# The sums of operands on VectorE instead of GpSimd in the first phase of a cross-attention kernel, with x's normalising one unit further to the front

## The chip, the cores and the metric

The kernel runs on one core of a Trainium2 chip. The metric is the device time of one execution in microseconds (us). The core has a matrix engine (TensorE, PE in the rows), VectorE (DVE), ScalarE (ACT), GpSimd (POOL) and a queue that issues the transfers (SyncE, SP). SBUF is the memory on the core and PSUM the banks into which TensorE adds up.

## What is computed

The inputs are float32: x of 8 x 128 x 512 and a context of the same shape. The block is a cross-attention with 32 heads of 128 columns, and then a feed-forward part with eight adapters.

```
h = layernorm(x)
a = h * rsqrt(mean(h^2) + eps) * ln_weight
q, k, v = a @ w_q.T, ctx @ w_k.T, ctx @ w_v.T          # 32 heads of 128
p = softmax(q @ k.T + position_bias, where mask)        # not scaled
x = x + h + (p @ v) @ w_out.T
y = layernorm(x)
x = x + y + y @ W.T + b + adapters weighted by a softmax over 8
```

## The kernel before

**Products in parts.** Each large product of float32 operands is made of three products: an operand is split in a high part (a copy by ScalarE, rounded for TensorE) and a low part (what is left, subtracted by VectorE), and high x high, low x high and high x low are added in PSUM. On top of that each block of four quarters is multiplied with seven products instead of eight, as Strassen and Winograd do. For that, sums of quarters of both operands are needed beforehand (S1 to S4 of the weights, T1 to T4 of the other side), and sums of products behind. One product (`product(n, k)`, k in the order 1, 2, 6, 5, 7, 4, 3) is six matmuls of 512 columns: two halves of the inner dimension by three parts.

**Units.** The first phase is a stream of 33 units, `STREAM`. A unit K is one pair of heads of the keys, a unit V one block of a chunk of the values. A chunk is three K and four V units (units 7m to 7m+6), four chunks make units 0 to 27, and units 28 to 32 are further pairs; unit `Q0` = 32 is the first pair of the queries, so it needs the normalised x. The second phase runs over pairs of heads: the next unit of queries, scores, softmax, values and output product. Transposed probabilities go through HBM there.

**Order of the work.** Every engine has its instructions in a fixed order, written out by hand; they wait for each other by semaphores alone. In step n of the first phase, TensorE does products 4 and 3 of unit n and 1, 2, 6, 5, 7 of unit n+1 (`product`). Product 4 waits for `u3_out`, and product 3 for `c22_out`. ScalarE copies products 7, 1, 4 and 6 out of PSUM (`u3_copy`, `t1_copy`, `c21_copy`, `u2_copy`). VectorE adds the cells (`c22_sum`, `c11_sum`, `c12_sum`, lines 784, 776 and 792).

**What feeds a K unit.** `load_kraw` fetches a pair's weights. ScalarE makes the high parts of the three raw quarters and of the four sums (`raw_high`, `sum_high`), VectorE the low parts (`raw_low`, `sum_low`, lines 748 and 752). The four sums of 128x256 come from GpSimd (`pair_sums`, line 410), two steps ahead. `ksum` has one buffer, so the sums for the next pair wait for `k_sum_lo` of this one.

**What feeds the V units.** The seven operands of a chunk's weights lie in `wide_hi` and `wide_lo`. Their four sums of 128x1024 come from GpSimd (`wide_sums`, line 426), in two halves. The high and low parts are made in the steps that `wide_steps` gives. The sums T1 and T2 of the context are made by VectorE and T3 and T4 by GpSimd at the start (lines 455 and 458), and the same holds for x near the end (lines 480 and 482).

**x near the end.** Step 24 loads x. VectorE takes the statistics of a half of x at step 25 and of the other at 26 (`half_stats`), and GpSimd the inverse roots. The halves are normalised at steps 26 and 28 (`half_normed`); the second uses the same room as the first, so it waits for four transposes. TensorE turns x between products at steps 27 and 28 (`x_turned`), ScalarE copies it out (`x_evacuated`), and steps 29 to 31 make its high and low parts (`x_high`, `x_low`, `x_steps`).

In the rows, `L746` is the subtraction of every low part, `L547` every copy by ScalarE, `L408` every GpSimd operation, and `ps` is PSUM. `wide_sum` (the sums of context and value weights) has the name `resid` in them, since it lies in that tensor; the raw value weights and x lie in `room`, and the raw context in `stage`.

## Time and profile before

| | |
|---|---|
| three runs | 877.44 us median (875.19 to 879.57) |
| profiled execution: its own time | 878.07 us |
| profiled execution: span from first to last instruction | 876.2 us |
| busy: TensorE, weight loads, VectorE, ScalarE, GpSimd | 828.7, 699.9, 575.1, 387.3, 383.9 us |
| mean granted TensorE clock | 0.990 |

Busy time counts an engine's instructions. A matmul's end is modelled, so a busy TensorE is not one at its peak. In rows of the trace, the bracket at the end is the time for which the engine stood still before the instruction, and what released it.

### The profile page before, as it was taken

Reading aid. Unit: us, or ns where it says so; the run is one execution under the profiler, and the core shown is the slowest. Engines: PE = TensorE matmul, PEld = TensorE weight load, DVE = VectorE, ACT = ScalarE, POOL = GpSimd, SP = SyncE. Lnnn points to the kernel's source line nnn. Section 1 sums busy time; section 2 is a strip of 40 time slices with the busy share of each in tenths; the row PEclk is TensorE's granted clock in tenths of the full one; section 3 lists DMA queues with packets and bytes.
Section 4 is the critical chain, followed back from the end, with each engine's and each line's share of the span. In section 5 each row is a group of like instructions: output and inputs, shape, how many; then the busy total and the mean of one; then the engine's idle time right before and its main releaser. Section 6 shows DMA issues by size and latency. Waiting matters only on the chain.

```text
span 876.2 us, 12663 instructions
## 1 busy us (share of the span) xinstructions
PE 828.7 (95%) x4192; PEld 699.9 (80%) x4192; DVE 575.1 (66%) x902; ACT 387.3 (44%) x952; POOL 383.9 (44%) x331
## 2 busy tenths in 40 slices
PE   4699999999999988889999999999999999978998
PEld 3488788788788776778888888888888888867897
DVE  6852742742653647787776777767877677787564
ACT  4442533532542455555445455444455444551221
POOL 5922512512510417575655555555555555242121
PEclk9999999999999999999999999999999999998999
DMA  7236436446536423776666666666666655761001
GB/s 281 96 110 215 148 128 206 153 146 192 155 140 209 145 108 123 248 224 205 184 194 204 201 196 184 179 206 204 210 176 182 203 179 180 244 192 38 13 37 48
DMA packets 123038, 146.45 MB, mean 167 GB/s; under 512 B 10976, under 2 KB 78688, under 8 KB 122848
## 3 DMA queue, kind: packets, MB, share of 16 engines
q1 hardware_dynamic: 122976, 145.67, 53.4%
q8 instruction: 34, 0.56, 0.3%
q14 instruction: 28, 0.23, 0.1%
HBM read 93.19 MB, written 52.43 MB: 166 GB/s over the span
## 4 chain that ended last, share of the span: by engine, by line
PE 57%; DVE 4%; issue 1%; POOL 1%; ACT 1%; ACTq 0%; DVEq 0%; POOLq 0%
PE ps L1164 7%; PE ps L1166 7%; PE ps L1165 7%; PE ps L1146 6%; PE ps L1135 6%; PE ps L1085 6%; PE ps L1087 6%; PE ps L1086 6%; PE ps L1206 1%; PE ps L1208 1%; PE ps L1207 1%; PE ps L1245 1%; PE ps L1244 1%; PE ps L1243 1%; POOL ksum L408 1%
## 5 line engine op out<-in xcount | busy, mean ns | idle before, releaser
L547 ACT ACTIVATE part<-ps 128x512 f32<-128x512 f32 x144 | 86.2, 599 | 314.4 <-PE ps L1087 311.6
L408 POOL TENSOR_TENSOR probs<-probs,row_scale 128x512 f32<-128x512 f32 x64 | 66.7, 1042 | 192.7 <-DVE row_scale L948 192.6
L1085 PE MATMUL ps<-c_hi,kw_hi 128*128 128x512 f32 x224 | 90.9, 406 | 26.3 <-DVE kw_lo L746 15.3
L1164 PE MATMUL ps<-wo_hi,at_hi 128*128 128x512 f32 x256 | 103.4, 404 | 0.0
L1166 PE MATMUL ps<-wo_hi,at_lo 128*128 128x512 f32 x256 | 101.1, 395 | 0.0
L1165 PE MATMUL ps<-wo_lo,at_hi 128*128 128x512 f32 x256 | 100.4, 392 | 0.0
L683 ACT ACTIVATE probs<-probs,neg_max 128x128 f32<-128x128 f32 x256 | 99.6, 394 | 1.4 <-DVE neg_max L920 1.4
L881 DVE TENSOR_TENSOR resid<-ps,resid 128x512 f32<-128x512 f32 x128 | 85.1, 685 | 21.9 <-PE ps L1166 21.8
L1085 PE MATMUL ps<-wide_hi,kw_hi 128*128 128x512 f32 x224 | 96.7, 431 | 0.7 <-ACT part L547 0.7
L408 POOL TENSOR_TENSOR ksum<-kraw 128x256 f32<-128x256 f32 x64 | 53.0, 849 | 94.1 <-DVE kw_lo L746 91.0
L1086 PE MATMUL ps<-c_lo,kw_hi 128*128 128x512 f32 x224 | 88.8, 396 | 0.0
L1087 PE MATMUL ps<-c_hi,kw_lo 128*128 128x512 f32 x224 | 88.7, 396 | 0.0
L1085 PE MATMUL ps<-wide_hi,c_hi 128*128 128x512 f32 x224 | 87.3, 390 | 1.2 <-DVE stage L790 1.0
L1087 PE MATMUL ps<-wide_hi,kw_lo 128*128 128x512 f32 x224 | 87.9, 392 | 0.0
L1086 PE MATMUL ps<-wide_lo,kw_hi 128*128 128x512 f32 x224 | 87.5, 391 | 0.0
L1086 PE MATMUL ps<-wide_lo,c_hi 128*128 128x512 f32 x224 | 87.2, 389 | 0.0
L1087 PE MATMUL ps<-wide_hi,c_lo 128*128 128x512 f32 x224 | 87.1, 389 | 0.0
L790 DVE TENSOR_TENSOR stage<-ps,part 128x512 f32<-128x512 f32 x48 | 33.1, 690 | 74.4 <-ACT part L547 41.4
L1146 PEld LDWEIGHTS ps<-probs_t,room 128*128 128x128 f32 x512 | 67.1, 193 | 16.3 <-issue 12.0
L1146 PE MATMUL ps<-probs_t,room 128*128 128x128 f32 x512 | 68.6, 277 | 10.3 <-DVE at_lo L746 4.1
L408 POOL TENSOR_TENSOR bias_mask<-room,mask_neg 128x512 f32<-128x512 f32 x64 | 74.4, 1164 | 6.4 <-DMA room<-bias 6.4
L1085 PEld LDWEIGHTS ps<-c_hi,kw_hi 128*128 128x128 f32 x224 | 43.0, 192 | 40.5 <-issue 14.9
(119 smaller groups left out, 1755.6 us busy)
## 6 DMA issues: line engine op xcount, KB each, us to landing
kraw<-wqk SPq DMA_DIRECT2D x32, 512.0 KB, 4.2
k_room<-stage SPq DMA_DIRECT2D x64, 256.0 KB, 2.0
v_room<-stage SPq DMA_DIRECT2D x64, 256.0 KB, 2.4
room<-k_room SPq DMA_DIRECT2D x64, 256.0 KB, 2.9
room<-v_room SPq DMA_DIRECT2D x64, 256.0 KB, 3.8
turn_room<-blocks_t SPq DMA_DIRECT2D x256, 64.0 KB, 1.8
probs_t<-turn_room SPq DMA_DIRECT2D x64, 256.0 KB, 3.9
room<-wv SPq DMA_DIRECT2D x16, 512.0 KB, 6.2
```

The lines of the kernel that those rows point to most:

```text
L408: return nc.gpsimd.tensor_tensor(o, a, b, op)
L547: return nc.scalar.activation(o, i, ACT.Copy)
L683: e = nc.scalar.activation(probs[:, s % 2, i, :], probs[:, s % 2, i, :], ACT.Exp, bias=neg_max[:, s % 2, i:i + 1], accum_out=row_sum[:, s ...
L881: nc.vector.tensor_tensor(resid[:, b, :], ps_o[i][:, :], resid[:, b, :], ALU.add).then_inc(o_added, 1)
L1085: pe.matmul(o, lh, rh, start=first and h == 0, stop=False, skip_group_check=True)
L1086: pe.matmul(o, lh, rl, start=False, stop=False, skip_group_check=True)
L1087: m = pe.matmul(o, ll, rh, start=False, stop=last and h == 1, skip_group_check=True)
L1135: m = pe.matmul(ps_s[s % 2][:, ts], q[:, ts], k_in[:, s % 4, ts], start=True, stop=True)
L1146: m = pe.matmul(ps_pv[:, ts], v_in[:, s % 4, ts], turned[:, :, i, :], start=True, stop=True)
L1164: pe.matmul(ps_o[i][:, :], ah, wh, start=(h == 0), stop=False)
L1165: pe.matmul(ps_o[i][:, :], ah, wl, start=False, stop=False)
L1166: m = pe.matmul(ps_o[i][:, :], al, wh, start=False, stop=(h == 1))
```

## The change

In the first phase VectorE takes all sums of operands: `pair_sums` and `wide_sums` for pairs 0 to 17 and the four chunks, and T3 and T4 of context and x. GpSimd keeps the constants and the two inverse roots in that phase. One semaphore counts T1 to T4 (`c_summed`, `x_summed`) where there was one for each engine. Loading x, its statistics, normalising, transposes and copying out stand one step earlier; its high and low parts begin at step 28 and are spread over four steps; ScalarE makes them behind `u2_copy`. In the second phase nothing is changed.

```diff
         def x_steps(n):
-            return {29: (1, 2), 30: (6, 5, 7), 31: (4, 3)}.get(n, ())
+            return {28: (1, 2), 29: (6, 5), 30: (7, 4), 31: (3,)}.get(n, ())
...
-                if n == 24:
+                if n == 23:
                     sp.wait_ge(v_lo_done, 7 * CHUNKS)
...
-            sp.wait_ge(x_t_dve, 1)
+            sp.wait_ge(x_summed, 1)
...
-            sp.wait_ge(x_t_pool, 2)
+            sp.wait_ge(x_summed, 4)
...
-                if n in (27, 28):
+                for k in x_steps(n):
+                    x_high(k)
+                if n in (26, 27):
                     for c in range(3):
-                        x_evacuated(C * (n - 27) + c)
+                        x_evacuated(C * (n - 26) + c)
...
+            def pair_sums(w):
+                r = kraw[:, w % 2]
+                dve.wait_ge(kraw_in[w % 2], 16 * (w // 2 + 1))
+                if w > 0:
+                    dve.wait_ge(k_sum_lo, w)
+                tt(ksum[:, 0], r[:, 3], r[:, 2], ALU.add).then_inc(k_summed, 1)
+                tt(ksum[:, 2], r[:, 0], r[:, 3], ALU.subtract).then_inc(k_summed, 1)
+                dve.wait_ge(k_summed, 4 * w + 1)
+                tt(ksum[:, 1], ksum[:, 0], r[:, 0], ALU.subtract).then_inc(k_summed, 1)
+                dve.wait_ge(k_summed, 4 * w + 3)
+                tt(ksum[:, 3], r[:, 1], ksum[:, 1], ALU.subtract).then_inc(k_summed, 1)
...
             c_low(1)
             raw_low(0)
+            pair_sums(0)
             c_low(2)
...
             c11_sum(1)
+            pair_sums(1)
             c_low(7)
+            dve.wait_ge(c_summed, 2)
+            tt(wide_sum[:, 3], c_quarter[:, CB21], wide_sum[:, 1], ALU.subtract).then_inc(c_summed, 1)
+            sum_low(1)
             c_low(4)
             c_low(3)
-            sum_low(1)
+            pair_sums(2)
+            wide_sums(0, True)
             for n in range(Q0 + 1):
                 c22_sum(n)
...
                     raw_low(PREPARED[n + 2])
                     sum_low(PREPARED[n + 2])
+                if n + 3 in PREPARED and 2 < PREPARED[n + 3] <= LAST_EARLY:
+                    pair_sums(PREPARED[n + 3])
+                if n == 0:
+                    wide_sums(0, False)
+                if n % 7 == 4 and n // 7 + 1 < CHUNKS:
+                    wide_sums(n // 7 + 1, True)
+                if n % 7 == 5 and n // 7 + 1 < CHUNKS:
+                    wide_sums(n // 7 + 1, False)
...
+                if n == 24:
+                    half_stats(0)
                 if n == 25:
-                    half_stats(0)
-                if n == 26:
                     half_stats(1)
                     half_normed(0)
+                if n == 26:
+                    half_normed(1)
```

The order of instructions shows the move at three places. In it, `L746` before and `L694` after are the low parts, `L782` and `L730` the c11 sum, `L790` and `L738` the c22 sum, `L796` and `L744` the c12 sum, and `L773` the sums of operands on VectorE.

VectorE from the low part of T3 of the context to the keys' low parts of pair 2, before:

```order
L746 TENSOR_TENSOR c_lo<-resid,c_hi 128x1024 [waits c_hi_done] x2
L746 TENSOR_TENSOR c_lo<-stage,c_hi 128x1024 [waits c_hi_done]
L746 TENSOR_TENSOR kw_lo<-ksum,kw_hi 128x1024 [waits k_sum_hi]
L790 TENSOR_TENSOR stage<-ps,part 128x512 [waits c_t_pool,u3_out,p5_done]
L746 TENSOR_TENSOR wide_lo<-room,wide_hi 128x1024 [waits v_hi_done] x2
L796 TENSOR_TENSOR stage<-ps,part 128x512 [waits u2_out,p3_done]
L746 TENSOR_TENSOR kw_lo<-kraw,kw_hi 128x768 [waits k_raw_hi]
L746 TENSOR_TENSOR kw_lo<-ksum,kw_hi 128x1024 [waits k_sum_hi]
```

The same place after, from the low part of T3 to the c22 sum of unit 0:

```order
L694 TENSOR_TENSOR c_lo<-resid,c_hi 128x1024 [waits c_hi_done]
L773 TENSOR_TENSOR resid<-stage,resid 128x1024 [waits c_summed]
L694 TENSOR_TENSOR kw_lo<-ksum,kw_hi 128x1024 [waits k_sum_hi]
L694 TENSOR_TENSOR c_lo<-resid,c_hi 128x1024 [waits c_hi_done]
L694 TENSOR_TENSOR c_lo<-stage,c_hi 128x1024 [waits c_hi_done]
L773 TENSOR_TENSOR ksum<-kraw 128x256 [waits k_sum_lo,kraw_in0]
L773 TENSOR_TENSOR ksum<-kraw 128x256
L773 TENSOR_TENSOR ksum<-ksum,kraw 128x256 [waits k_summed]
L773 TENSOR_TENSOR ksum<-kraw,ksum 128x256 [waits k_summed]
L773 TENSOR_TENSOR resid<-room 128x1024 [waits vraw_in3,vraw_in2,c_lo_done,vraw_in1,vraw_in0]
L773 TENSOR_TENSOR resid<-resid,room 128x1024 [waits v_summed]
L738 TENSOR_TENSOR stage<-ps,part 128x512 [waits c_summed,u3_out,p5_done]
```

T4, the sums for pair 2 and the first two wide sums stand now between the c11 sum of unit 1 and the c22 sum of unit 0, and the low part of pair 1's sums has moved ahead of the last two low parts of the context. ScalarE's order at this place is the old one: T3, product 6, T4, B22 (`stage`), and then `kw_hi<-ksum` of pair 1.

VectorE in steps 5 and 6, from the c12 sum of unit 5 to the c11 sum of unit 7, before:

```order
L796 TENSOR_TENSOR stage<-ps,part 128x512 [waits spilled1_3,u2_out,p3_done]
L746 TENSOR_TENSOR kw_lo<-kraw,kw_hi 128x768 [waits k_raw_hi]
L746 TENSOR_TENSOR kw_lo<-ksum,kw_hi 128x1024 [waits k_sum_hi]
L790 TENSOR_TENSOR stage<-ps,part 128x512 [waits spilled0_2,u3_out,p5_done]
L746 TENSOR_TENSOR wide_lo<-room,wide_hi 128x1024 [waits v_hi_done] x2
L782 TENSOR_TENSOR stage<-ps,part 128x512 [waits spilled1_0,p2_done,t1_out]
```

The same place after:

```order
L744 TENSOR_TENSOR stage<-ps,part 128x512 [waits spilled1_3,u2_out,p3_done]
L694 TENSOR_TENSOR kw_lo<-kraw,kw_hi 128x768 [waits k_raw_hi]
L694 TENSOR_TENSOR kw_lo<-ksum,kw_hi 128x1024 [waits k_sum_hi]
L773 TENSOR_TENSOR ksum<-kraw 128x256 [waits k_sum_lo,kraw_in0]
L773 TENSOR_TENSOR ksum<-kraw 128x256
L773 TENSOR_TENSOR ksum<-ksum,kraw 128x256 [waits k_summed]
L773 TENSOR_TENSOR ksum<-kraw,ksum 128x256 [waits k_summed]
L773 TENSOR_TENSOR resid<-room 128x1024
L773 TENSOR_TENSOR resid<-room,resid 128x1024 [waits v_summed]
L738 TENSOR_TENSOR stage<-ps,part 128x512 [waits spilled0_2,u3_out,p5_done]
L694 TENSOR_TENSOR wide_lo<-room,wide_hi 128x1024 [waits v_hi_done] x2
L730 TENSOR_TENSOR stage<-ps,part 128x512 [waits spilled1_0,p2_done,t1_out]
```

Four small and two wide sums stand now between the keys' low parts and the c22 sum of unit 6. The same six stand there in each of the first three chunks.

ScalarE from the copy of product 6 of unit 31 to the copy of product 4 of unit 31, before:

```order
L547 ACTIVATE part<-ps 128x512 [waits c12_out,p6_done]
L547 ACTIVATE part<-ps 128x512 [waits c22_out,p7_done]
L547 ACTIVATE part<-ps 128x512 [waits c11_out,p1_done]
L547 ACTIVATE wide_hi<-room 128x1024 [waits x_t_pool]
L547 ACTIVATE wide_hi<-room 128x1024 [waits x_out]
L547 ACTIVATE stage<-ps 128x512 [waits spilled1_1,p4_done]
```

The same place after:

```order
L500 ACTIVATE part<-ps 128x512 [waits c12_out,p6_done]
L500 ACTIVATE wide_hi<-room 128x1024 [waits x_summed] x2
L500 ACTIVATE part<-ps 128x512 [waits c22_out,p7_done]
L500 ACTIVATE part<-ps 128x512 [waits c11_out,p1_done]
L500 ACTIVATE stage<-ps 128x512 [waits spilled1_1,p4_done]
```

The high part of x's T4 (`x_summed`) stands now ahead of the copy of product 7 of unit 31, where it stood behind that copy and the next.

## Rows read from the trace of the kernel before

**Rows 1.** The page, part 1: TensorE's busy us, share and instructions.

```profile
PE 828.7 (95%) x4192; PEld 699.9 (80%) x4192; DVE 575.1 (66%) x902; ACT 387.3 (44%) x952; POOL 383.9 (44%) x331
```

**Rows 2.** Stretches: start:end, length, busy us (instructions), clock, DMA share, GB/s.

```profile
0.00:50.00 50.00, 30.61 (x108) 22.59 (x109) 39.23 (x28) 22.92 (x28) 38.07 (x29) 0.93 0.48 180
...
312.00:356.00 44.00, 36.96 (x166) 29.22 (x165) 31.37 (x33) 23.45 (x32) 20.36 (x14) 1.00 0.40 135
```

**Rows 3.** Pair sums and their parts, to 356 us: duration min/median/max in ns.

```profile
L408 POOL TENSOR_TENSOR ksum<-kraw x36: 723/742/1774, 4.6 to 345.4; 128x256 f32<-128x256 f32 x36
...
L547 ACT ACTIVATE kw_hi<-ksum x18: 1040/1057/1063, 11.6 to 350.6; 128x1024 fp32r<-128x1024 f32 x18
...
L746 DVE TENSOR_TENSOR kw_lo<-ksum,kw_hi x18: 1211/1221/3402, 16.0 to 352.0; 128x1024 fp32r<-128x1024 f32 x18
```

**Rows 4.** Timeline, steps 5 and 6: start us, us, engine, line, operation, idle before.

```profile
91.98 2.41 POOL L408 TENSOR_TENSOR resid<-room 128x1024 f32<-128x1024 f32 x1
...
93.26 5.55 DVE L746 TENSOR_TENSOR wide_lo<-room,wide_hi 128x1024 fp32r<-128x1024 f32 x2 [1.56 <-ACT wide_hi L547]
...
94.35 3.38 POOL L408 TENSOR_TENSOR resid<-room,resid 128x1024 f32<-128x1024 f32 x1
...
99.93 0.94 DVE L746 TENSOR_TENSOR kw_lo<-kraw,kw_hi 128x768 fp32r<-128x768 f32 x1
...
101.02 0.47 PE L1085 MATMUL ps<-c_hi,kw_hi 128*128 128x512 f32 x1 [1.22 <-DVE kw_lo L746]
```

**Rows 5.** Timeline: c22 sums on VectorE, and GpSimd's first sum of chunk 1.

```profile
71.96 0.69 DVE L790 TENSOR_TENSOR stage<-ps,part 128x512 f32<-128x512 f32 x1 [4.08 <-ACT part L547]
...
74.06 2.40 POOL L408 TENSOR_TENSOR resid<-room 128x1024 f32<-128x1024 f32 x1 [24.61 <-DMA room<-wv]
...
81.48 0.69 DVE L790 TENSOR_TENSOR stage<-ps,part 128x512 f32<-128x512 f32 x1 [4.08 <-ACT part L547]
...
149.59 0.69 DVE L790 TENSOR_TENSOR stage<-ps,part 128x512 f32<-128x512 f32 x1 [4.08 <-ACT part L547]
```

**Rows 6.** Timeline of the first 43 us.

```profile
9.55 0.77 PE L1085 MATMUL ps<-c_hi,kw_hi 128*128 128x512 f32 x1 [9.55 <-DVE kw_lo L746]
...
9.64 3.15 POOL L408 TENSOR_TENSOR resid<-stage 128x1024 f32<-128x1024 f32 x1 [2.18 <-DMA stage<-ctx_t]
...
10.46 3.40 DVE L828 TENSOR_TENSOR resid<-stage 128x1024 f32<-128x1024 f32 x1
...
32.97 0.68 DVE L790 TENSOR_TENSOR stage<-ps,part 128x512 f32<-128x512 f32 x1
...
33.70 0.79 PE L1085 MATMUL ps<-c_hi,kw_hi 128*128 128x512 f32 x1 [4.90 <-DVE stage L790]
...
42.16 0.60 ACT L547 ACTIVATE part<-ps 128x512 f32<-128x512 f32 x1 [1.76 <-PE ps L1087]
```

**Rows 7.** Timeline of the end of the first phase.

```profile
285.12 0.60 ACT L547 ACTIVATE part<-ps 128x512 f32<-128x512 f32 x1 [2.12 <-PE ps L1087]
...
293.17 0.69 DVE L802 BATCH_NORM_STATS2 stats<-resid 128x6 f32<-128x512 f32 x1
...
297.10 1.91 DVE L821 TENSOR_SCALAR room<-resid,mean_var,inv_root 128x512 f32<-128x512 f32 x4
...
299.66 0.50 PE L1085 MATMUL ps<-wide_hi,c_hi 128*128 128x512 f32 x1 [0.98 <-DVE stage L790]
...
318.49 1.53 PE L1097 MATMUL ps<-ident,room 128*128 128x128 f32 x12 [3.11 <-DVE room L821]
...
336.87 0.50 PE L1085 MATMUL ps<-c_hi,kw_hi 128*128 128x512 f32 x1 [1.40 <-DVE stage L790]
...
342.95 0.50 PE L1085 MATMUL ps<-c_hi,kw_hi 128*128 128x512 f32 x1 [1.71 <-ACT part L547]
...
353.13 2.36 DVE L746 TENSOR_TENSOR wide_lo<-room,wide_hi 128x1024 fp32r<-128x1024 f32 x2
...
354.60 0.60 ACT L547 ACTIVATE part<-ps 128x512 f32<-128x512 f32 x1 [2.12 <-PE ps L1087]
```

139 lines of the change are left out of this document (56 added, 83 removed).

## The prediction, made before the changed kernel ran

> **What bounds the kernel now.** I read the page's busy shares first. TensorE is busy 95% of the span [rows 1], so only time in which it stands still can be won, and that time has to be found by stretches. The table of stretches [rows 2] shows where much of it lies. The first 50 us hold 30.61 us of TensorE work, so nearly 20 are lost there, and a granted clock of 0.93 means that some matmuls ran at the lower level. From 312 to 356 us, 7 are lost. The second phase, from about 358 us on, is not touched by the diff.
>
> Then I looked at what VectorE does in those places. A subtraction of 128x1024 with both inputs in SBUF takes 1.21 to 1.22 us as a rule, and up to 3.40 at worst [rows 3]. The long ones lie beside GpSimd's own additions: two of them took 5.55 us together while GpSimd ran its two wide sums of 2.41 and 3.38 us [rows 4], where two in a row elsewhere take 2.36 [rows 7]. The first sum of the kernel took 3.40 on VectorE beside 3.15 on GpSimd [rows 6]. So each wide sum on GpSimd costs VectorE 1.6 us or more when they meet. The SBUF — State Buffer page of the Trainium skill (SBUF: two separate sides) says that the two engines share a port pair that one instruction holds to its end while the other stands still. By that rule the slow-down would be a whole instruction of the other engine, 2.41 and 3.38; the two subtractions lost 5.55 - 2.36 = 3.2 for 5.8 us of GpSimd's work, so the trace shows the loss but not a full one for both, and the sum below needs only the rows.
>
> The delay reaches TensorE: the pair of subtractions pushes the low part of the next key weights to 99.93 + 0.94, and TensorE starts 0.15 later, having stood still for 1.22 [rows 4]. In full it costs more than the idle gap. One unit takes 9.52 us (71.96 to 81.48), seven would take 66.64, and seven took 68.11 (81.48 to 149.59) [rows 5]. So every chunk of seven units loses 1.47.
>
> **Prices of the change.** On VectorE a wide sum (128x1024) is the same instruction as the subtraction, 1.22, and two in a row are 2.36, so 1.14 each in a row [rows 3, 7]. A 128x256 sum does not occur there. From 1024 columns at 1.22 and 512 at 0.69 [rows 3, 5] the line gives 0.42 at 256, and 0.34 in a row. Its bounds are nothing and GpSimd's own 0.742 [rows 3]; I take 0.34, as the same line fits two sizes. Four of them for one pair of heads, with about 0.1 for one wait on the sum before, are 1.45. A hand-over to TensorE is 0.15 [rows 4]. A unit is seven products in 9.52, so 1.36 each.
>
> **Middle: three chunks.** VectorE now carries three sets of small sums and four wide sums per chunk, 4.4 + 4.7 = 9.1 us in some 66. The tightest place is unit 7m+5. The copy of product 7 comes 0.7 ahead of a c22 sum, and product 3 three products (4.08) behind product 7. So for unit 5, whose c22 sum is at 81.48 [rows 5], product 3 ends at 81.48 - 0.7 + 4.08 + 1.36 = 86.2, and then VectorE does the c12 sum (0.6) and the two low parts (0.87 and 1.14) until 88.8. Behind them now stand small sums and two wide sums, until 88.8 + 1.45 + 2.3 = 92.6, and then the c22 sum of unit 6, old at 91.00. TensorE wants that one with product 3, at 91.00 - 0.7 + 4.08 = 94.4, and it is there by 93.3: hidden, with 1 us of slack. Then the two subtractions take 2.36 and not 5.55, and the low part that TensorE waited for is ready near 98.0, 1.8 before it is wanted (99.8, where the gap of 1.22 begins). The other chunks repeat this: **3 x 1.47 = 4.4 gained**. The first two wide sums stand behind the c12 sum of unit 4 and wait for loads; GpSimd's sum on the same data started at 74.06, when the load was in [rows 5], and VectorE comes to it near 78.8, so that wait takes nothing.
>
> **Start.** VectorE first gets faster. Its first subtraction meets no GpSimd sum any more, so the first product starts near 9.0 and not 9.55 [rows 6]. From 8.8 on VectorE does 1.45 of small sums, one low part and T1 and T2 of the context (3.4 + 0.1), until 13.8; then 10.4 us of further work until T4 (low parts 0.87 and four of 1.14, two c11 sums of 0.6, T3 1.14, 1.45 of small sums, T4 1.14), so T4 is ready near 24.1. Here a new wait appears. In the new order the low part of the second set of key sums stands ahead of c_low(4) and c_low(3), but ScalarE makes its high part behind c_high(4) and c_high(3), and c_high(4) waits for T4. ScalarE's three copies, 1.06 each and 0.95 in a row [rows 3], end at 27.1, so VectorE stands still for 3 us, with c_low(4), c_low(3), the third set of small sums, two wide sums and the c22 sum of unit 0 queued behind. Added up: 27.1 + 3 x 1.14 + 1.45 + 2.4 = 34.4 for the start of that c22 sum, where it was 32.97 [rows 6]. TensorE waits for it with product 3 of unit 0, at the lower level of the clock (after the old gap of 4.90 the first matmul took 0.79 [rows 6], after a short gap 0.47 [rows 4]). It starts at 35.2 and not 33.70: 1.5 late. But behind it the old kernel waited a second time, because the third set of sums came late from GpSimd and held ScalarE (the copy at 42.16 marks the end of product 7 of unit 1 [rows 6]). With those sums early, that wait goes: product 3 takes 2.7 at half speed, until 37.9, and the three products behind it 4.1 and a little for the rest at that level: 42.3, for 42.16. The start comes out **even, 0.2 lost**. Its bounds are 1.5 gained, if the 3 us do not reach TensorE in full, and 3 lost, if the second wait stays too.
>
> **End of the phase.** Normalising x moves one unit ahead, so its statistics, 3.93 us per half (293.17 to 297.10), and the 1.91 of normalising [rows 7] meet units 25 and 26. By the same rule as above the c12 sum of unit 25 ends 4.08 - 0.6 = 3.5 ahead of the copy at 285.12 [rows 7] (product 7 of unit 26 ends three products behind product 3 of unit 25), at 281.6. From there VectorE does 1.45 + 3.93 + 1.9 and starts the c22 sum of unit 26 at 288.9; TensorE wants it 4.08 behind the copy, at 289.2, and gets it at 289.6. This 0.4 takes the place of 0.98 [rows 7]. The second half's normalising waits now for the fourth transpose of the first, some 2 us, beside products. It ends near 299, and the transposes want it near 304, so the 3.11 gap goes whole. From there I laid the units out in the same way, one every 9.52, plus the transposes (1.53 for twelve [rows 7], so 2.04 for sixteen, twice). The c22 sums of units 29 and 30 come 0.25 and 0.1 late, where 1.40 stood before. In step 30 VectorE reaches x's T4 behind the c12 sum, both low parts and the small sums, 0.6 + 0.87 + 1.14 + 1.45 + 1.2 = 5.3 after product 3 of unit 30 (333.3 by this layout), at 338.6. ScalarE's copy of T4 (1.0) waits for it, and the u3 copy (0.6) behind that, until 340.2; product 4 of unit 31 wants it at 338.8. TensorE waits 1.5, in place of 1.71. Reckoned waits are then 0.4 + 0.25 + 0.1 + 1.5 = 2.25 for 0.98 + 3.11 + 1.40 + 1.71 = 7.2: 4.95 less. The old stretch from 285.12 to 354.60 is 69.48 long [rows 7]; six units (57.12), transposes (4.1) and these waits make 68.4, so 1.1 more was lost about them, at each restart. Half of that goes too: **5.5 gained**. The loads for the second phase, all released by sums of the last units, move along.
>
> **Sum.** 4.4 + 5.5 - 0.2 = 9.7 us. The profiled execution took 878.07 (its span 876.2), 0.63 above the median of 877.44. Scaled to the median: 877.4 - 9.7 = 867.7, about 1.1% less. The three runs spread by 4.4 us, and about 0.5% is what a measurement of this kernel can tell from no change.
>
> **Rivals.**
> - *The start eats it.* The 3 us wait reaches TensorE in full, the copies of unit 1 stay late, and more matmuls run at the lower clock: 3 to 4 us lost there. For it: the queue order is certain. Against it: the old second wait had a cause that is gone. Time 871 to 872. Chance 0.12.
> - *The units near the end do not shift.* The four c22 sums there have almost no slack, so each of five or six units pays 0.5 to 1: the end gives 1 to 2 and the whole 5 to 6. Time 872 to 873.5. Chance 0.10.
> - *VectorE becomes the bound* (the other side). If a sum on VectorE costs what it costs on GpSimd, 2.40 and 0.74 [rows 3, 5], because the slow-down had another cause than GpSimd, the c22 sum of unit 6 comes 4 later, 3 past its slack, and thrice that is 9 lost where 4.4 was hoped for; the end loses some 6 more and the start 7: about 890. The slack of the middle is spent from 1.45 us for a wide sum, and at about 1.8 the whole is back at the old time. Against it: subtractions of that size are 1.22 wherever GpSimd is idle. Chance 0.04.
> - *Nothing shows*: the phase is shortened but the second phase, whose transposes through HBM set its own pace at first, takes it back. At most the first transposed blocks do (a wait of some 3 us). Chance 0.06, time 871 to 876.
>
> The VectorE: DVE Perf Modes page of the Trainium skill (The TRN2 errata) holds that operations from SBUF pay a fixed cost each, 58 cycles, and advises against small tiles. For 256 columns that is an estimate of 0.33 us, near my 0.34, and the 18 sets would cost what is reckoned here; by the page's other figure, 151 cycles, one is 0.42.
>
> **Chances and range.** The forecast holds with 0.68 and gives 864.5 to 871. With the first, second and fourth rivals the range is 864 to 873. Faster by over 0.5% (under 873.05) 0.87, within 0.5% 0.09, slower 0.04.
>
> **What would show it.** Right: no VectorE instruction of 128x1024 over 1.3 us before the second phase; no TensorE gap at three places of the middle; a VectorE wait of about 3 us for ScalarE near 24 us; the TensorE gap before product 3 of unit 0 ending near 35; no gap ahead of the transposes; one gap of 1 to 2 us a unit ahead of the last; the same second phase. Wrong: 128x256 sums of 0.7 us on VectorE, c22 sums late in every chunk, or a second phase that is longer.

## The result and the profile after

The changed kernel takes **867.77 us** (median of four runs, 866.45 to 869.05), the kernel before 878.51 beside it (875.19 to 880.14). The ratio is 0.989, with a 95% interval of 0.9867 to 0.991: about 1.1% faster. The forecast was 867.7. As a number it holds; of its terms the middle of the first phase holds, the start and the end are off by 0.5 and 0.8 us, both to the worse, and 2.7 us of the profiled difference came from a place that the forecast did not name. So the close number is in part luck. What the sum credited to the sums of operands also reads otherwise once the two parts are run alone.

The profiled execution of after took 866.45 us, with a span of 864.8 (before: 878.07 and 876.2). The page, part 1 with the clock and GpSimd's slices of part 2 (answers to [rows 1]):

```profile
PE 825.8 (95%) x4192; PEld 698.4 (81%) x4192; DVE 595.9 (69%) x994; ACT 387.1 (45%) x952; POOL 260.4 (30%) x239
...
POOL 0000000000000000665555556555555555342121
PEclk9799999999999999999999999999999999999999
```

GpSimd is idle in nearly all of the first phase. VectorE has 92 instructions more, and is busy for 20.8 us more; that is less than the 92 take by themselves, since other instructions of VectorE are shorter now (the 19 subtractions `wide_lo<-room` fell from 1.88 to 1.22 us on average). TensorE's busy time is lower by 2.9 with the same count of instructions; its mean granted clock is 0.992, where it was 0.990.

**Durations.** The tile of the pair sums and their parts to 356 us (duration min/median/max in ns; answers to [rows 3]):

```profile
L773 DVE TENSOR_TENSOR ksum<-kraw x36: 415/419/427, 8.7 to 333.7; 128x256 f32<-128x256 f32 x36
...
L694 DVE TENSOR_TENSOR kw_lo<-ksum,kw_hi x18: 1216/1220/1226, 14.7 to 343.6; 128x1024 fp32r<-128x1024 f32 x18
```

A small sum takes 0.42, where GpSimd took 0.74, and the longest low part is 1.226, where it was 3.402.

**Middle.** The timeline of VectorE in steps 5, 6 and 12 (answers to [rows 4, 5]); the bracket is its idle time:

```profile
82.15 0.69 DVE L738 TENSOR_TENSOR stage<-ps,part 128x512 f32<-128x512 f32 x1 [0.21 <-ACT part L500]
...
91.18 1.22 DVE L773 TENSOR_TENSOR resid<-room 128x1024 f32<-128x1024 f32 x1
92.31 1.22 DVE L773 TENSOR_TENSOR resid<-room,resid 128x1024 f32<-128x1024 f32 x1
93.45 0.68 DVE L738 TENSOR_TENSOR stage<-ps,part 128x512 f32<-128x512 f32 x1
94.05 2.35 DVE L694 TENSOR_TENSOR wide_lo<-room,wide_hi 128x1024 fp32r<-128x1024 f32 x2
...
148.79 0.69 DVE L738 TENSOR_TENSOR stage<-ps,part 128x512 f32<-128x512 f32 x1 [0.21 <-ACT part L500]
```

Seven units take 148.79 - 82.15 = 66.64, where they took 68.11. The two subtractions that took 5.55 take 2.35.

**Start.** The timeline (answers to [rows 6]):

```profile
8.97 0.77 PE L1089 MATMUL ps<-c_hi,kw_hi 128*128 128x512 f32 x1 [8.97 <-DVE kw_lo L694]
...
23.24 1.22 DVE L773 TENSOR_TENSOR resid<-stage,resid 128x1024 f32<-128x1024 f32 x1
...
27.48 1.23 DVE L694 TENSOR_TENSOR kw_lo<-ksum,kw_hi 128x1024 fp32r<-128x1024 f32 x1 [3.01 <-ACT kw_hi L500]
...
29.94 0.76 PE L1089 MATMUL ps<-c_hi,kw_hi 128*128 128x512 f32 x1 [4.88 <-issue]
...
34.75 0.68 DVE L738 TENSOR_TENSOR stage<-ps,part 128x512 f32<-128x512 f32 x1
...
35.49 0.79 PE L1089 MATMUL ps<-c_hi,kw_hi 128*128 128x512 f32 x1 [2.65 <-DVE stage L738]
...
42.87 0.60 ACT L500 ACTIVATE part<-ps 128x512 f32<-128x512 f32 x1 [2.14 <-PE ps L1091]
```

The new wait of VectorE for ScalarE is there, 3.01 us long, and the c22 sum of unit 0 is 1.8 later than before. The wait reaches TensorE at product 4 of unit 0 already. The row at 29.94 names no releaser, but for unit 0 that product also waits for `c_lo(4)` (`c_lo_done`), which stands right behind VectorE's wait and ends at 29.84, so product 4 starts at 29.94, where before started it at 27.15. In the first 50 us the granted clock is 0.90, where it was 0.93 [rows 2].

**End of the phase.** The timeline (answers to [rows 7]):

```profile
281.38 0.60 ACT L500 ACTIVATE part<-ps 128x512 f32<-128x512 f32 x1 [2.12 <-PE ps L1091]
...
285.87 0.50 PE L1089 MATMUL ps<-wide_hi,c_hi 128*128 128x512 f32 x1 [0.44 <-DVE stage L738]
...
293.51 1.92 DVE L769 TENSOR_SCALAR room<-resid,mean_var,inv_root 128x512 f32<-128x512 f32 x4 [1.60 <-PE ps L1101]
...
301.44 1.47 PE L1101 MATMUL ps<-ident,room 128*128 128x128 f32 x12
...
318.78 0.50 PE L1089 MATMUL ps<-c_hi,kw_hi 128*128 128x512 f32 x1 [0.42 <-DVE stage L738]
...
328.88 0.50 PE L1089 MATMUL ps<-c_hi,kw_hi 128*128 128x512 f32 x1 [0.27 <-DVE stage L738]
...
336.10 1.06 ACT L500 ACTIVATE wide_hi<-room 128x1024 fp32r<-128x1024 f32 x1 [2.59 <-DVE room L773]
...
337.69 0.50 PE L1089 MATMUL ps<-c_hi,kw_hi 128*128 128x512 f32 x1 [1.69 <-ACT part L500]
```

The transposes follow on without a gap, and four waits of 2.82 us in all stand where before had 7.2.

**One ruler for all kernels.** The copy of product 7 marks the end of that product. Taken at units 1, 26 and 32, it cuts the first phase in three; all later tables use these three stretches, each read from one profile.

| | start (to unit 1) | middle (units 1 to 26) | end (units 26 to 32) | first phase ends |
|---|---|---|---|---|
| before | 42.16 | 242.96 | 69.48 | 354.60 |
| after | 42.87 | 238.51 | 64.80 | 346.18 |
| difference | +0.71 | -4.45 | -4.68 | -8.42 |

The second phase starts 8.42 earlier and keeps that: the copies of the output weights lie 8.41 earlier in every pair of heads up to 748 us. The last one is 8.68 earlier and the end of the span 11.4. So 2.7 us of the profiled difference arise behind the last pair, in code that the change does not touch (below).

### The profile page after: what moved, and what is told of

It is laid out like the page before. It is cut to its first block, busy times and chain, and to the rows that moved or that the text cites. A ratio compares the mean times of both kernels' runs of the same rounds, so it can differ in the third digit from the quotient of the medians.

```text
span 864.8 us, 12660 instructions
## 1 busy us (share of the span) xinstructions
PE 825.8 (95%) x4192; PEld 698.4 (81%) x4192; DVE 595.9 (69%) x994; ACT 387.1 (45%) x952; POOL 260.4 (30%) x239
## 4 chain that ended last, share of the span: by engine, by line
PE 56%; DVE 3%; issue 1%; ACT 0%; ACTq 0%; DVEq 0%
PE ps L1168 7%; PE ps L1170 7%; PE ps L1169 7%; PE ps L1150 6%; PE ps L1139 6%; PE ps L1089 6%; PE ps L1091 6%; PE ps L1090 6%; PE ps L1212 1%; PE ps L1210 1%; PE ps L1211 1%; PE ps L1249 1%; PE ps L1248 1%; PE ps L1247 1%; DVE resid L936 1%
## 5 line engine op out<-in xcount | busy, mean ns | idle before, releaser
L408 POOL TENSOR_TENSOR inv_root<-variances,minus_half 128x1 f32<-128x1 f32 (+1 forms) x10 | 8.2, 820 | 304.5 <-DVE variances L761 280.3
L1139 PEld LDWEIGHTS ps<-room,stage 128*128 128x128 f32 x512 | 66.9, 191 | 5.0
```

The lines of the kernel that those rows point to most:

```text
L408: return nc.gpsimd.tensor_tensor(o, a, b, op)
L1139: m = pe.matmul(ps_s[s % 2][:, ts], q[:, ts], k_in[:, s % 4, ts], start=True, stop=True)
```

## Experiments

The numbers behind "end" are those of the ruler. The kernel before, timed beside each group, was 878.87, 877.93, 878.98 and 878.63 us.

### Each part of the change alone

`e1_sums_only` has the sums on VectorE as in after, and x where it stood before. Its diff against after, cut:

```diff
-                if n == 24:
-                    half_stats(0)
                 if n == 25:
+                    half_stats(0)
+                if n == 26:
                     half_stats(1)
                     half_normed(0)
-                if n == 26:
+                if n == 28:
                     half_normed(1)
...
-                if n in (26, 27):
+                if n in (27, 28):
```

> One part alone: the first phase's sums of operands are on VectorE as in the changed kernel, and x's normalising and transposes stand where they stood before. If the gain in the middle is that of the sums alone, the copy of the last product ends its first-phase stretch (281.4 us in the changed kernel) at the same distance from the copy of product 1 as in the changed kernel, 238.5 us, against 243.0 before, and unit 0 of the first phase keeps the loss of 0.7 us at its end. At the end of the first phase the late transposes of x should leave TensorE's wait of about 3.1 us in its place, so the end gives back some 2 us less than in the changed kernel's or even loses against before (VectorE now has the sums, some 1.5 us a chunk, ahead of x there): 0 to -2 us. Sum: 2 to 4 us under the kernel before, about 875. A rival theory, that the sums only pay if x moves too because the two share VectorE's queue, expects no time under the kernel before.

`e2_x_only` is the kernel before with x's steps as in after (the same lines the other way round, the sums on GpSimd).

> The other part alone: the sums stay on GpSimd, and x's normalising and transposes stand one unit further to the front. The middle should keep its period of 68.1 us for 7 units (66.6 in the changed kernel), with long VectorE subtractions of wide_lo beside GpSimd's sums, and the start should be that of the kernel before. TensorE's wait of 3.1 us for x's room at 318 us should be gone. Expected: about 3 us under the kernel before, 875. If the two parts add up, this one's gain and that of the sums alone should together give the 8.4 us by which the changed kernel's second phase starts earlier; if the end's gain needs both (VectorE slowed by GpSimd's sums there), the two fall short of it by 2 us or more.

| | start | middle | end | median us | ratio to before (95%) |
|---|---|---|---|---|---|
| before | 42.16 | 242.96 | 69.48 | | |
| sums alone | 43.00 | 238.52 | 77.28 | 878.81 | 1.0012 (0.9992 to 1.0033) |
| sums alone, second profile | 43.25 | 238.52 | 77.27 | 878.85 | 1.0009 (0.998 to 1.0038) |
| x alone | 42.55 | 242.95 | 61.31 | 868.57 | 0.9899 (0.9876 to 0.9921) |
| both (after) | 42.87 | 238.51 | 64.80 | 867.77 | 0.9889 (0.9867 to 0.991) |

Both expectations were wrong in size, and in a way that changes the story; for the sums alone it is the rival, no time under the kernel before, that came. **x alone brings the whole gain that can be measured, and the sums alone none.** By the ruler x alone ends the first phase 7.8 us sooner and the sums alone end it 4.2 later, together 3.6 for the 8.4 of the whole change: the sums need the early x. The sums do win their 4.44 us in the middle, to the hundredth as in after. But at the end of the phase they cost 7.80 where x stands late and still 3.49 where it stands early (64.80 against 61.31), and at the start 0.3 (42.87 against 42.55) to 1.1 (43.25 against 42.16). One order of work gives starts from 42.80 to 43.91 in nine profiles of after and of kernels that differ from it only behind 41 us, so the start is known no better than that; in the one of 43.91, the run with small additions, TensorE's granted clock from 36 to 44 us is 0.68, where after has 0.82. So with x early the sums are worth 4.44 - 3.49 - 0.32 = 0.6 us in this order of the queue, and without it they lose 4.2 by the ruler.

Why they cost so much there shows in VectorE's queue. In the kernel with the sums alone, TensorE's waits between 285 and 355 us are these:

```profile
297.72 0.50 PE L1088 MATMUL ps<-wide_hi,c_hi 128*128 128x512 f32 x1 [2.64 <-DVE stage L738]
318.59 2.47 PE L1100 MATMUL ps<-ident,room 128*128 128x128 f32 x12 [3.55 <-DVE room L769]
341.06 0.79 PE L1088 MATMUL ps<-c_hi,kw_hi 128*128 128x512 f32 x1 [3.83 <-DVE stage L738]
```

and VectorE ahead of the last of them does this without a pause:

```profile
331.90 0.76 DVE L773 TENSOR_TENSOR ksum<-kraw 128x256 f32<-128x256 f32 x2
332.58 0.42 DVE L773 TENSOR_TENSOR ksum<-ksum,kraw 128x256 f32<-128x256 f32 x1
333.04 0.42 DVE L773 TENSOR_TENSOR ksum<-kraw,ksum 128x256 f32<-128x256 f32 x1
333.38 2.48 DVE L773 TENSOR_TENSOR room<-room 128x1024 f32<-128x1024 f32 x2
335.77 2.36 DVE L694 TENSOR_TENSOR wide_lo<-room,wide_hi 128x1024 fp32r<-128x1024 f32 x2
338.05 2.35 DVE L773 TENSOR_TENSOR room<-room 128x1024 f32<-128x1024 f32 x2
340.32 0.68 DVE L738 TENSOR_TENSOR stage<-ps,part 128x512 f32<-128x512 f32 x1
```

The c22 sum that TensorE waits for stands behind 8.4 us of sums and low parts for later units. Behind each of the three waits a part of TensorE's work ran at the lower of its two levels (the granted clock is 0.69 from 297 to 301 us, 0.79 from 315 to 322 and 0.50 from 341 to 345), so a wait costs more than its length. The same twelve transposes take 2.47 here and 1.47 in after, and the stretch's granted clock is 0.91, where before, after and x alone have 1.00:

```profile
281.50:358.80 77.30, 67.24 (x284) 0.91 0.36 119
```

The second profile of this kernel has the same three waits and again 0.91.

> The same kernel as the first run (only the sums on VectorE), for a second profile. In the first one its first phase ended 4.2 us later than before, and yet its median is that of the kernel before. If the stretches do not vary, unit 1 ends at 43.0, units 1 to 26 take 238.5, and the end of the phase 77.3 us again. If what varies is TensorE's granted clock behind the waits at the end of the phase (it was 0.91 there in the first profile), the end takes 73 to 77 us in this one with a higher clock, and the start and middle are unchanged.

The start, middle and end repeated within 0.3 us; the variant in which the clock differs did not come. But the two profiled executions took 880.64 and 881.07 us, some 2 us over this kernel's medians, at a mean clock of 0.980; its 20 executions have 0.979 to 0.988, and the five under 877 us have 0.984 or more. So the two profiles may show the end at its dearer. What stays open: by the ruler this kernel is 4.2 us later than before, by the span of its profile 2.8, and by the medians nothing (the ratio's interval ends at 2.9 us). The end of the program, below, moves by that much from one execution to the next.

### What GpSimd's reading costs VectorE

Four kernels are the changed one with work added on GpSimd that nothing waits for, in the units where its sums stood before. The diff of the first, with additions (`idle_wide` is `idle_small` with seven in place of four):

```diff
+            def idle_small():
+                for i in range(4):
+                    tt(junk_b[:, 0:256], junk_a[:, 0:256], junk_a[:, 256:512], ALU.add).then_inc(junk_done, 1)
+                    count[0] += 1
+                    pool.wait_ge(junk_done, count[0])
...
+            for n in range(24):
+                if n + 3 in PREPARED and PREPARED[n + 3] > 2:
+                    pool.wait_ge(k_sum_lo, PREPARED[n + 3])
+                    idle_small()
+                if n % 7 == 4 and n // 7 + 1 < CHUNKS:
+                    for q in range(4):
+                        pool.wait_ge(vraw_in[q], 16 * (n // 7 + 2))
+                    idle_wide()
+                if n % 7 == 5 and n // 7 + 1 < CHUNKS:
+                    idle_wide()
```

> The changed kernel, with work added on GpSimd that nothing waits for: where the kernel before had its sums in the middle chunks, GpSimd adds two 256-column pieces of a tile of its own into another (four for the small sums, seven for each pair of wide ones), reading and writing SBUF as the old sums did. Theory A, that the 1.47 us for each chunk came from GpSimd's operations and VectorE's slowing one another at SBUF: the subtractions of wide_lo beside it become longer than 2.4 us a pair again, and the period of 7 units goes from 66.6 back to between 67.5 and 68.1 us, for a loss of 3 to 4.5 us against the changed kernel. Theory B, that it came from the sums arriving late (GpSimd is slower and starts each after VectorE): nothing waits for the added work, so the period stays at 66.6 us and the time at the changed kernel's 868.

The second replaces each group by fills of `junk_b`, eight or fourteen in a row:

```diff
-                for i in range(4):
-                    tt(junk_b[:, 0:256], junk_a[:, 0:256], junk_a[:, 256:512], ALU.add).then_inc(junk_done, 1)
+                for i in range(8):
+                    nc.gpsimd.memset(junk_b[:, :], 1.0).then_inc(junk_done, 1)
```

> The same as the last, but the added work on GpSimd only fills a tile with a constant (memset of 256 columns, eight or fourteen in a row), so it writes SBUF and reads nothing. If what slows VectorE is any access of GpSimd to SBUF, the period of 7 units rises as with the added sums, by 0.5 us or more in each chunk; if it is GpSimd's reading of two operands, the period stays at 66.6 us and the time at 868.

The third is the first without the two blocks that call `idle_wide`.

> The changed kernel with only the four small additions (256 columns) a unit added on GpSimd, in each unit from the fourth on, and not the seven beside each pair of wide sums. With all of them the stretch of units 1 to 26 took 248.7 us instead of 238.5, in six waits of 1.3 to 2.1 us, and all six stand where a chunk's wide sums are made. If it is the wide units' full queue on VectorE that turns slower operations into waits, the small ones alone cost nothing in the four or five units of seven that have room, and little or nothing in the others: the stretch takes 238.5 to 241 us. If each addition on GpSimd costs its share, it takes about 243 to 245 us (they are about half of the added work).

The fourth has copies in place of the additions:

```diff
-                    tt(junk_b[:, 0:256], junk_a[:, 0:256], junk_a[:, 256:512], ALU.add).then_inc(junk_done, 1)
+                    nc.gpsimd.tensor_copy(out=junk_b[:, 0:256], in_=junk_a[:, 0:256]).then_inc(junk_done, 1)
```

> The same places and counts as in the run with the added sums, but each added operation copies 256 columns of one tile into another, so GpSimd reads one operand and writes one. The fills, which only write, cost nothing; the sums, which read two operands, cost 10.2 us in the stretch of units 1 to 26. If any reading by GpSimd slows VectorE's two-operand operations, VectorE's wide_lo subtractions beside it are longer than 1.22 us each and the stretch takes 2 us or more above 238.5; if only GpSimd's operations with two operands do, it takes 238.5.

| added on GpSimd | operands read | middle | against after | wide sums on VectorE beside it |
|---|---|---|---|---|
| nothing (after) | | 238.51 | | 1.22 |
| fills, small and wide | 0 | 238.52 | 0.0 | 1.22 |
| copies, small and wide | 1 | 239.57 | +1.1 | 1.41 |
| additions, small only | 2 | 243.10 | +4.6 | 1.76 and 1.21 |
| additions, small and wide | 2 | 248.71 | +10.2 | 1.76 |

The medians follow: 866.72 with the fills, 870.12 with the copies, 874.08 with the small additions, 877.55 with all. VectorE in step 5 beside the additions, with two of GpSimd's additions:

```profile
91.86 0.85 DVE L802 TENSOR_TENSOR ksum<-kraw,ksum 128x256 f32<-128x256 f32 x1
92.50 0.81 POOL L410 TENSOR_TENSOR junk_b<-junk_a 128x256 f32<-128x256 f32 x1
92.63 1.76 DVE L802 TENSOR_TENSOR resid<-room 128x1024 f32<-128x1024 f32 x1
93.39 1.60 POOL L410 TENSOR_TENSOR junk_b<-junk_a 128x256 f32<-128x256 f32 x1
94.31 1.76 DVE L802 TENSOR_TENSOR resid<-room,resid 128x1024 f32<-128x1024 f32 x1
96.00 0.68 DVE L767 TENSOR_TENSOR stage<-ps,part 128x512 f32<-128x512 f32 x1
```

and at the same place beside the fills:

```profile
90.88 0.43 DVE L802 TENSOR_TENSOR ksum<-kraw,ksum 128x256 f32<-128x256 f32 x1
91.22 1.22 DVE L802 TENSOR_TENSOR resid<-room 128x1024 f32<-128x1024 f32 x1
92.36 1.22 DVE L802 TENSOR_TENSOR resid<-room,resid 128x1024 f32<-128x1024 f32 x1
93.49 0.68 DVE L767 TENSOR_TENSOR stage<-ps,part 128x512 f32<-128x512 f32 x1
```

The rows show three things. An operation of VectorE whose two inputs lie in SBUF is slowed by GpSimd's additions, 0.43 to 0.85 and 1.22 to 1.76. The c22 sum, which has one input in PSUM, stays at 0.68. And the fills slow nothing. This is what the Trainium skill's page SBUF — State Buffer (Who interferes with whom) states: a VectorE operation with two inputs in SBUF contends with a GpSimd operation that reads SBUF, and not with one that only writes. Theory B falls, since nothing waits for the added work and yet the middle loses. So reading by GpSimd beside VectorE is enough to make the middle lose. That it is also what the kernel before lost rests on rows 4, where TensorE waited behind the two stretched subtractions.

By how much an operation is stretched can be read as well. These are the two subtractions of rows 4 one by one:

```profile
93.26 2.22 DVE L746 TENSOR_TENSOR wide_lo<-room,wide_hi 128x1024 fp32r<-128x1024 f32 x1 [1.56 <-ACT wide_hi L547]
95.39 3.42 DVE L746 TENSOR_TENSOR wide_lo<-room,wide_hi 128x1024 fp32r<-128x1024 f32 x1
```

GpSimd's first wide sum ends at 91.98 + 2.41 = 94.39, 1.13 behind the start of the first subtraction, which takes 1.22 + 1.00. GpSimd's second ends at 97.73, 2.34 behind the start of the second, which takes 1.22 + 2.20. And it works the other way too: GpSimd's second sum begins 1.13 ahead of the end of the first subtraction and takes 3.38, where such a sum alone takes 2.40 (74.06 in rows 5).

So whichever of the two begins second stands still for what is left of the other's operation, less 0.14 us, and then takes its own time. The additions above do the same: the one at 92.50 ends 0.68 behind 92.63, and 1.76 is 1.22 + 0.54. All 31 operations of VectorE on two inputs in SBUF that began while such a GpSimd operation ran in the first phase of before, and all 57 in the run with all additions, fit this to within 0.02 us.

The trace thus agrees with the rule that the prediction took from the Trainium skill's page SBUF — State Buffer (SBUF: two separate sides), by which one instruction holds the ports to its end; the prediction's own remark, that rows 4 show no full loss, was a misreading, since the first subtraction began when GpSimd's sum was more than half done.

The copies lie between: the middle lost 1.1 us with them, where I expected 2 or more if reading counts. They stretch VectorE in the same way, but for less time, since a copy of 256 columns takes 0.40 by itself and an addition 0.73:

```profile
91.86 0.48 POOL L438 COPY junk_b<-junk_a 128x256 f32<-128x256 f32 x1
92.00 1.41 DVE L802 TENSOR_TENSOR resid<-room 128x1024 f32<-128x1024 f32 x1
```

The copy ends 0.34 behind the sum's start, and 1.41 is 1.22 + 0.19. One operand read by GpSimd is enough.

The loss is larger than the 3 to 4.5 us that I expected, and 10.2 is more than twice what before lost to its own sums. Now each of VectorE's sums, 9 us a chunk, can meet an addition, and each one that does waits for the rest of it: beside the additions the c22 sum of unit 6 starts at 96.00, beside the fills at 93.49, and that is more than the unit had to spare. TensorE's waits in the run with all additions lie in the two units of a chunk in which wide sums are made. These two stand in the first chunk, and again 70.04 us later in the second and the third:

```profile
96.73 0.50 PE L1118 MATMUL ps<-wide_hi,c_hi 128*128 128x512 f32 x1 [1.77 <-DVE stage L767]
107.58 0.50 PE L1118 MATMUL ps<-c_hi,kw_hi 128*128 128x512 f32 x1 [1.02 <-DVE stage L767]
```

With the small ones alone only the first of each two is left, 1.22 long, three times. (That run's expectation names six waits of 1.3 to 2.1 us with all additions; in the timeline they are 1.77 and 1.02 to 1.04.) The expectation set "the full queue", 238.5 to 241 us, against "a share for each", 243 to 245. By the number, 243.10, it is the second that came, and the first was a miss. By the place of the waits it is the queue: the slowed small sums are hidden in the units that have room and cost 1.5 us in the one that has not. So the place supports the queue, and the number alone does not separate the two.

### The start and the end by themselves

`e5_start_a` exchanges two steps of ScalarE, `e6_start_b` moves VectorE's first c22 sum forward as well, `e7_end_gaps` moves the last units' sums behind the c22 sum, and `e8_both` has the edits of the last two. On ScalarE:

```diff
             u2_copy(0)
+            sum_high(1)
             c_high(4)
             c_high(3)
-            sum_high(1)
```

On VectorE at the start, in addition:

```diff
-            pair_sums(2)
-            wide_sums(0, True)
             for n in range(Q0 + 1):
                 c22_sum(n)
+                if n == 0:
+                    pair_sums(2)
+                    ks = ()
+                if n == 1:
+                    ks = (1, 2) + ks
...
                 if n == 0:
+                    wide_sums(0, True)
                     wide_sums(0, False)
```

On VectorE at the end (T1 and T2 of x; T3 and T4 are moved in the same way):

```diff
                 c22_sum(n)
+                if n < Q0 and n + 2 in PREPARED and 2 < PREPARED[n + 2] and n + 2 >= 28:
+                    pair_sums(PREPARED[n + 2])
+                if n == 28:
+                    dve.wait_ge(x_out, 2 * C)
+                    dve.wait_ge(xt_done, 2 * C)
+                    tt(x_sum[:, 0], x_quarter[:, XB12], x_quarter[:, XB11], ALU.subtract).then_inc(x_summed, 1)
...
-                if n + 3 in PREPARED and 2 < PREPARED[n + 3] <= LAST_EARLY:
+                if n + 3 in PREPARED and 2 < PREPARED[n + 3] and n + 3 < 28:
                     pair_sums(PREPARED[n + 3])
```

> The changed kernel with one pair of steps exchanged at the start: ScalarE rounds the sums of unit 1 ahead of the copy of c for unit 4 (in the changed kernel VectorE waits 3.0 us at 24.5 us for that rounding, with the sum for unit 0's output behind it in its queue). If that wait is what holds VectorE, its wait is under 0.5 us, the first output sum ends 2 to 3 us sooner (31.7 instead of 34.7), and all of the program behind it moves up by 2 to 3 us: about 865.5. The rival: the start is bound by something else behind it (the transposed c arriving, TensorE's own queue), and the copy of product 1 stays at 42.9 us within 0.5.

> As the last, and on VectorE the output sum of unit 0 stands ahead of the pair sums for unit 2 and the wide sums of unit 0, and the low parts of the wide tiles stand one step later. Theory: TensorE's product 3 waits only for that output sum, so it can start near 28.5 instead of 35.5 us, and the copy of product 1 ends near 35 instead of 42.9: 7 to 8 us under the changed kernel, about 860. The rival: the delayed sums and low parts come late instead, so that TensorE waits for them in the next unit, and only 2 to 4 us are won.

> The changed kernel from unit 28 of the first phase on: the small sums and x's four groups of transposes stand behind the output sum in VectorE's queue, in its own wait, and no longer ahead of the parts that TensorE waits for. TensorE's four waits there (0.44, 0.42, 0.27 and 1.7 us) should be gone or under 0.3 together, and the second phase starts 2.5 to 3.8 us earlier: about 864.5. The rival: the room of x's turned tiles is then late, one wait takes the place of the four, and under 1 us is won.

> Both of the last two edits together, start and end. If start and end are independent, their gains add: 10 to 12 us under the changed kernel, 856 to 858. The rival: from the start on only a queue further back sets the time (loads of the chunks, GpSimd's row work), which takes up a part of it: 5 to 9 us.

| | start | middle | end | median us (range) | ratio to before (95%) |
|---|---|---|---|---|---|
| after | 42.87 | 238.51 | 64.80 | 867.77 | 0.9889 |
| ScalarE's pair exchanged | 41.00 | 238.51 | 64.79 | 863.89 (863.0 to 866.35) | 0.9843 (0.9814 to 0.9873) |
| and the c22 sum ahead | 34.48 | 238.74 | 64.84 | 860.94 (860.73 to 861.3) | 0.9807 (0.9783 to 0.983) |
| sums behind c22 at the end | 43.01 | 238.51 | 60.75 | 863.71 (860.48 to 865.31) | 0.9834 (0.9805 to 0.9863) |
| start and end together | 34.57 | 238.72 | 60.74 | 858.52 (854.36 to 858.73) | 0.9764 (0.9735 to 0.9793) |

VectorE's wait of 3.01 held the first c22 sum: with two steps of ScalarE exchanged the wait is gone and the sum starts at 31.93 and not at 34.75. Only 1.9 of these 2.8 us reach the end of the start, where TensorE works at its lower level in both (0.50 from 30 to 36 us). The far larger piece is the place of that sum in the queue: with it ahead of the sums for later units, the sum starts at 27.96, and the start is 8.4 us shorter than after's. Of these, 6.8 are the earlier sum; the rest goes with the clock, which is 1.00 from 30 to 44 us, where after has 0.50 up to 36 us and 0.82 from there to 44.

```profile
26.82 1.22 DVE L694 TENSOR_TENSOR c_lo<-stage,c_hi 128x1024 fp32r<-128x1024 f32 x1
27.96 0.68 DVE L738 TENSOR_TENSOR stage<-ps,part 128x512 f32<-128x512 f32 x1
```

At the end all of TensorE's waits ahead of the last copy are gone, and the stretch is 4.05 us shorter, with not one sum removed: only their place in VectorE's queue is another. The end then takes 60.75, which is less than with x alone (61.31), and the first phase ends at 342.27, 4.5 us sooner than with x alone (346.81; the medians are 863.71 and 868.57). So what the sums cost at the end came from their place in the queue and not from their work: well placed, they are worth what they win in the middle. By the medians the three edits alone gave 3.9, 6.8 and 4.1, for 2 to 3, 7 to 8 and 2.5 to 3.8 expected; by the ruler 1.9, 8.4 and 4.05. Start and end add by the ruler (8.3 + 4.1, less 0.2 lost in the middle, is 12.2) and come to 9.2 us in the medians, which is less than the 10 to 12 expected. Whether the same moves would pay in the kernel before, with the sums on GpSimd, was not run. The kernel with both edits is the fastest of all that ran, 2.4% under before.

### A second profile of after

> The changed kernel itself, for a second profile. If the stretches are those of the order of work, start, middle and end are 42.9, 238.5 and 64.8 us again to 0.3 us. The stretch from the last copy of output weights (773 us) to the end took 91.6 us in the first profile and 94.3 in the kernel before's; if that difference is only the granted clock behind TensorE's last short waits, this one may show either, and nothing between them.

Start, middle and end are 43.16, 238.53 and 64.82: within 0.3 us. The last stretch is 92.0.

### The end of the program

From the last copy of output weights to the end of the span, the twelve experiments, before and after show two groups: 91.5 to 92.0 us in six profiles (after, its second profile, and four more), 93.7 to 94.4 in eight (before among them). TensorE's two waits of over 0.5 us in it are the same in before and after, 2.00 and 1.87 us. What differs is the granted clock. TensorE by stretches of 5 us in before (start:end, length, busy us (matmuls), clock, DMA share, GB/s):

```profile
790.00:795.00 5.00, 5.00 (x20) 0.66 0.35 93
...
805.00:810.00 5.00, 5.00 (x27) 0.69 0.02 3
```

and in after:

```profile
785.00:790.00 5.00, 5.00 (x27) 1.00 0.37 105
...
795.00:800.00 5.00, 5.00 (x38) 1.00 0.02 5
```

Behind a wait of 2.0 us (ended at 789.63 before, at 781.28 after) and behind one of 1.9 us (804.36 and 794.57) before fell to a mean of 0.66 and 0.69 of full speed, so to 1.2 GHz for a part of it, and after stayed at 2.4 GHz. Those two stretches alone lose 5 x 0.34 + 5 x 0.31 = 3.2 us of full speed, enough for the 2.7. By the profiles alone the change could have a part in this: the four without the whole change (before, x alone, and the two of the sums alone) all lie in the longer group, and the ten with it fall six to four. The executions' own times say more. Of 49 executions of before, timed beside the experiments, 18 took 875.1 to 877.2 us at a mean clock of 0.990 to 0.994, and 31 took 877.9 to 881.0 at 0.984 to 0.990. So before has a shorter time by such a step as well; where in it the step lies is not known. Whether the share of each differs from kernel to kernel, so that a part of the 10.7 us between the medians is owed to the change by this way, no run here settles.

## Why the prediction came out as it did

**Price of a sum on VectorE: right.** I took 0.34 in a row and about 0.1 for a wait. The set of four takes 10.21 - 8.74 = 1.47, for the 1.45 of the working; the spacing of two in a row is 0.76 - 0.42 = 0.34, and a single one takes 0.42. By the Trainium skill's page VectorE: DVE Perf Modes (The TRN2 errata) the estimate with 151 fixed cycles is 0.42, which is the length measured; the estimate with its 58 is 0.33, which is near the spacing and not the length.

**Middle: right.** 4.45 gained for 4.4, no gap at the three places, and the c22 sum of unit 6 11.3 behind that of unit 5 (93.45 - 82.15), where the layout had 11.1 (92.6 - 81.48). The cause is borne out by the runs with added work. The reading of rows 4 beside it was wrong: they do show that each engine stands still for the rest of the other's operation.

**Start: direction right, size off, one wait missed.** Nearly each point came: first product at 8.97 (9.0 forecast), VectorE's wait of 3.01 (3), c22 sum at 34.75 (34.4), TensorE at 35.49 (35.2), copy of product 7 at 42.87 (42.3). Two terms were mis-sized. "T4 is ready near 24.1": it was 24.46, and that brings the c22 sum 0.35 later. And "a little for the rest at that level": behind product 3 the chain took 42.87 - 35.49 = 7.38 where the working had 7.1. The wait of TensorE for `c_lo(4)` ahead of product 4 (4.88) was not in the working; it cost no time of its own, as product 3 waited for the c22 sum behind it. 0.7 was lost and not 0.2, in this profile; the second profile of after shows 1.0, and x alone, which changes nothing there, shows 0.4, so 0.2 and 0.7 are within what the clock alone moves. The working saw the long queue ahead of the first c22 sum, counted it rightly, and did not ask what it would be worth to have it elsewhere: 8.4 us, together with ScalarE's exchange.

**End: 4.7 gained, not 5.5.** The reckoned waits were 0.4, 0.25, 0.1 and 1.5; they are 0.44, 0.42, 0.27 and 1.69, so 2.82 for 2.25. The 3.11 went whole, and the wait of the second half's normalising is 1.60 where "some 2" stood. The rest that goes with restarts is 64.80 - 57.12 - 4.1 - 2.8 = 0.8, where the working kept half of 1.1.

**The credit: not what I would have said.** The sum of 9.7 reads as if 4.2 came from the sums and 5.5 from x. Run alone, x gives 8.2 at the end and the sums take 3.5 of it back. The prediction worked out the end for both parts at once and never priced it with the sums left on GpSimd, so it could not see that the sums, in the queue order of this change, pay for themselves and hardly more. My two expectations for the parts, 875 each, carried the same fault: the first was 4 us low and the second 6 high.

**Second phase: wrong as stated.** "The same second phase" holds up to 748 us, to the hundredth. Behind it the profiles differ by 2.7 us through the clock, which the forecast did not foresee; without it the profiled difference is 8.7 and not 11.4. The forecast gained 9.7: 1.3 too much in the first phase, and 2.7 that it did not foresee behind it. That 867.7 met the median so well is in part the luck that these two offset each other.

**The rivals.** "The start eats it" fell with 0.7 lost for 3 to 4. "The units near the end do not shift" had the right mechanism: three c22 sums there came late, by 0.3 to 0.4 and not by 0.5 to 1. "VectorE becomes the bound" fell in the middle, but with the sums alone VectorE's queue is what TensorE waits for at the end of the phase, and not through a high price of a sum. "Nothing shows" fell.

## What to carry to other kernels

Work moved to a faster engine pays where it removes a collision, and is paid for where it stands in the queue ahead of what the bound engine waits for: price each stretch of the program for itself, and each half of the change alone. Before moving work between engines, look at its place in the queue. Here reordering the start and the end without one instruction removed gave 9.2 us on top, where moving 92 sums in the first order had given less than 1; about 4 of the 9.2 are the sums' own gain, which their place in the queue had hidden. GpSimd's reading of SBUF and VectorE's operations with two inputs there should be planned like the work of one engine: GpSimd filled tiles beside VectorE for nothing, but adding there doubled VectorE's small operations.

## What the runs showed of the hardware that was not expected

- A VectorE operation with two inputs in SBUF and a GpSimd operation that reads SBUF exclude each other nearly whole: the second to begin takes its own time and the rest of the first, less 0.14 us (1.22 became 2.22 with 1.13 left, and 3.42 with 2.34 left). So it is the length of GpSimd's operation that counts: beside copies of 0.40 us a wide sum took 1.41, beside additions of 0.73 it took 1.76.
- The granted clock behind waits of 1.9 to 2.0 us differs from profile to profile (0.66 and 0.69 in before, 1.00 in after and its second profile, for the same waits), and the last stretch takes 91.5 to 92.0 or 93.7 to 94.4 us with it.
